# ViT tower on one core: FFN's last maximum in the multiplying pass, signed products a token at a time

## The edit

ScalarE makes the magnitudes |up| of thirds 1 and 2 as it goes through the evictions of the gate matmuls (VectorE makes third 0), and, once scale 3 is known, the rounded magnitudes of all three thirds of `sig` into `gate`. VectorE multiplies the two magnitudes and takes the maximum in one instruction for each third. The signed integers of `sig` are made by ScalarE a token (768 columns) at a time, and the signed product of a token is made by VectorE just ahead of that token's rounding; the first stands between the maximum's last reduce and the reading of the matmul that turns it. The low half of `e_gate` on GpSimd waits for the first token's integers, no longer for the sixth product. ScalarE's last two weight casts wait for `ff_prod` 6. The list scheduler is given 2.1 for "o" in place of 1.2.

```diff
     for s in range(S):
-        part(dve, "o", s, 1.2, s - 1.5, [after(dve, "o", s - 1)])
+        part(dve, "o", s, 2.1 if s else 1.2, s - 1.5, [after(dve, "o", s - 1)])
...
+        up_size = [place_at(ATTN, 2 * S * P), None, h1q]
...
+        up_size[1] = place_at(ATTN + F_AT + 2 * 2048, 2 * S * P)
...
                 pool.wait_ge(ew_hi_set, i + 1)
                 if i == 1:
-                    pool.wait_ge(ff_prod, 6)
+                    pool.wait_ge(o_ready, 1)
                 split(w, hi).then_inc(ew_lo_set, 1)
...
                 nc.scalar.copy(dst, bank(ff_bank(n), 320)).then_inc(ff_kept, 1)
+                if n in (16, 20):
+                    act.wait_ge(up_whole, 1)
+                    c = n // 4 - 3
+                    nc.scalar.activation(up_size[c], whole(up)[:, THIRDS[c]], ACT.Abs).then_inc(size_set, 1)
...
             act.wait_ge(q_third, 1)
-            for sl in THIRDS[1:]:
-                nc.scalar.activation(whole(sig)[:, sl], sig[:, sl], ACT.Copy, scale=qinv[:, 3:4]).then_inc(third_scaled, 1)
+            for sl in THIRDS:
+                nc.scalar.activation(whole(gate)[:, sl], sig[:, sl], ACT.Abs, scale=qinv[:, 3:4]).then_inc(third_scaled, 1)
+            act.wait_ge(third_scaled, 3)
+            for s in range(S):
+                cols = slice(s * P, (s + 1) * P)
+                x, y = (v.rearrange("p (c n) -> p c n", c=6)[:, :, cols] for v in (sig, whole(sig)))
+                nc.scalar.activation(y, x, ACT.Copy, scale=qinv[:, 3:4]).then_inc(third_scaled, 1)
             act.wait_ge(ff_mm, 24)
             nc.scalar.copy(rounded(e_gate_hi), e_gate).then_inc(ew_hi_set, 1)
...
             act.wait_ge(wt_kept, len(WB))
+            act.wait_ge(ff_prod, 6)
             for w, hi in ((rT, rT_hi), (shT, shT_hi)):
                 nc.scalar.copy(rounded(hi), w).then_inc(ew_hi_set, 1)
...
                         nc.vector.tensor_scalar(whole(up), up, qinv[:, 1:2], None, ALU.mult).then_inc(up_whole, 1)
+                        dve.wait_ge(up_whole, 1)
+                        first = whole(up)[:, THIRDS[0]]
+                        nc.vector.scalar_tensor_tensor(out=up_size[0], in0=first, scalar=-1.0, in1=first, op0=ALU.mult, op1=ALU.max).then_inc(up_whole, 1)
...
             for c, sl in enumerate(THIRDS):
                 if c == 0:
-                    link(nc.vector.tensor_scalar(whole(sig)[:, sl], sig[:, sl], qinv[:, 3:4], None, ALU.mult))
-                else:
-                    dve.wait_ge(third_scaled, c)
-                nc.vector.tensor_tensor(sig[:, sl], whole(sig)[:, sl], whole(up)[:, sl], ALU.mult).then_inc(ff_prod, 1)
-            for c, sl in enumerate(THIRDS):
-                dve.wait_ge(ff_prod, 3 + c + 1)
-                m = nc.vector.tensor_reduce(pmax[:, c:c + 1], sig[:, sl], AX.X, ALU.max, apply_absolute_value=True)
-            link(m)
+                    dve.wait_ge(up_whole, 2)
+                    dve.wait_ge(size_set, 2)
+                dve.wait_ge(third_scaled, c + 1)
+                nc.vector.tensor_tensor_reduce(out=gate[:, sl], in0=whole(gate)[:, sl], in1=up_size[c], scale=1.0, scalar=0.0,
+                                               op0=ALU.mult, op1=ALU.max, accum_out=pmax[:, c:c + 1]).then_inc(ff_prod, 1)
+            dve.wait_ge(ff_prod, 6)
             nc.vector.tensor_reduce(gm, pmax[:, 0:3], AX.X, ALU.max).then_inc(gmax_part, 1)
...
+            def product_of(s):
+                cols = slice(s * P, (s + 1) * P)
+                dve.wait_ge(third_scaled, 3 + s + 1)
+                link(nc.vector.tensor_tensor(sig3[:, :, cols], sig3i[:, :, cols], up3i[:, :, cols], ALU.mult))
+
+            product_of(0)
             global_max(4, (fold[:, 1:2], fold[:, 3:4]))
...
             for step, i in TAIL["DVE"]:
                 if step == "o":
+                    if i:
+                        product_of(i)
                     to_integers(sig3[:, :, i * P:(i + 1) * P], 4).then_inc(o_ready, 1)
```

More of the change, by code:

```diff
@@ L700, in bass_vit_tower @@
         gate_q, sig_ready, o_ready = sem("gate_q"), sem("sig_ready"), sem("o_ready")
-        tok_max, sig_made, q_third, third_scaled = sem("tok_max"), sem("sig_made"), sem("q_third"), sem("third_scaled")
-        down_mm, down_read = sem("down_mm"), sem("down_read")
+        tok_max, sig_made, q_third, third_scaled, size_set = (sem("tok_max"), sem("sig_made"), sem("q_third"),
+                                                                  sem("third_scaled"), sem("size_set"))
+        down_mm = sem("down_mm")
         ff_prod, res_read, tail_var, tail_rstd, normed = (sem("ff_prod"), sem("res_read"), sem("tail_var"), sem("tail_rstd"),
@@ L2167, in _ @@
             link(nc.vector.tensor_scalar(fold[:, 3:4], fold[:, 1:2], 1.0 / 32767.0, None, ALU.mult))
+            sig3, sig3i, up3i = (x.rearrange("p (c n) -> p c n", c=6) for x in (sig, whole(sig), whole(up)))
+            def product_of(s):
[3 more added lines that the diff above has]
+            product_of(0)
             global_max(4, (fold[:, 1:2], fold[:, 3:4]))
-            sig3 = sig.rearrange("p (c n) -> p c n", c=6)
             def moments_of(x, s):
```

## The computation

```python
def act_qdq(x):
    qmax = 2.0 ** (ACT_BITS - 1) - 1.0
    scale = jnp.maximum(jnp.max(jnp.abs(x)) / qmax, 1e-12)
    return jnp.clip(jnp.round(x / scale), -qmax - 1.0, qmax) * scale
...
x = act_qdq(x)
up = act_qdq(x @ lpbq_dequant(w_up).T)
gate = act_qdq(x @ lpbq_dequant(w_gate).T)
sig = fixed_qdq_u16(jax.nn.sigmoid(gate))
gate = act_qdq(gate * sig)
o = act_qdq(gate * up)
return o @ lpbq_dequant(w_down).T
...
h = _layernorm(h + _L0_ffn_ref(h, L0_ffn_w_gate, L0_ffn_w_up, L0_ffn_w_down), axis=-1)
h = _layernorm(h + _L1_attn_ref(h, L1_attn_WQ, L1_attn_WK, L1_attn_WV), axis=-1)
h = _layernorm(h + _L1_ffn_ref(h, ...), axis=-1)
```

## The kernel as it stood

| | |
|---|---|
| time, median of 3 runs (lowest to highest) | 491.13 us (488.96 to 491.44) |
| the profiled execution's own time | 492.11 us |
| its span | 490.1 us |
| busy: TensorE matmul, VectorE, ScalarE, GpSimd | 443.9, 332.0, 214.1, 157.7 us |
| chain that ended last, by engine | PE 73%, DVE 15%, ACT 4%, issue 3%, POOL 2% |
| its longest pieces between 346 and 365 us | PE 3.68 (L781), DVE 4.30 (L2159), DVE 4.19 (L2162) |
| ScalarE's cast of `e_gate` to its high half (L1725) | 1.88 us |
| ScalarE's copies of the last two weight batches (L790, at 356.36 us) | 0.66 us |

### One profiled run, no edit

How to read it: one execution, slowest core, us unless ns; L and a number is a source line. 1 busy time by engine, 2 the same in 40 slices (tenths; PEclk the granted TensorE clock), 3 DMA queues, 4 the chain that set the end, 5 groups by cost and what they waited for, 6 DMA issues and landing times.

```text
span 490.1 us, 9430 instructions
## 1 busy us (share of the span) xinstructions
PE 443.9 (91%) x3612; PEld 376.3 (77%) x3612; DVE 332.0 (68%) x788; ACT 214.1 (44%) x431; POOL 157.7 (32%) x128
## 2 busy tenths in 40 slices
PE   4999999999998999789999998885479889999996
PEld 2789999998987979548877886784448549995996
DVE  2466885687588567545478866766997588967533
ACT  1363536636545755213132534256841447541610
POOL 1462236534812950007500360221034000273720
PEclk9999999999999999869999999998699999997999
DMA  8954510000040140023000003920000000000000
GB/s 307 383 158 186 210 63 1 2 0 3 5 168 0 40 156 1 0 86 104 3 5 3 4 1 115 249 95 1 0 0 0 1 1 1 0 3 0 1 23 32
DMA packets 21962, 29.56 MB, mean 60 GB/s; under 512 B 9424, under 2 KB 17520, under 8 KB 21920
## 3 DMA queue, kind: packets, MB, share of 16 engines
q1 hardware_dynamic: 21920, 28.98, 18.1%
HBM read 28.32 MB, written 0.66 MB: 59 GB/s over the span
## 4 chain that ended last, share of the span: by engine, by line
PE 73%; DVE 15%; ACT 4%; issue 3%; POOL 2%; DMA 1%; SPq 1%; DVEq 0%; ACTq 0%; POOLq 0%
PE psum L379 41%; PE psum L1557 4%; PE psum L1398 4%; PE psum L1196 3%; PE psum L1466 3%; PE psum L1171 3%; PE psum L1369 2%; PE psum L1348 2%; PE psum L1480 2%; PE psum L1280 2%; DMA vec_rows<-in_L_tok_ga_ln_kv_b_dram 1%; PE psum L781 1%; PE psum L1532 1%; DVE small L1874 1%; DVE at L1830 1%
## 5 line engine op out<-in xcount | busy, mean ns | idle before, releaser
L379 PE MATMUL psum<-at,at 118*128 118x256 f32 (+7 forms) x1482 | 255.7, 326 | 0.9 <-DVE at L1986 0.4
L379 PEld LDWEIGHTS psum<-at,at 128*128 128x128 f32 (+1 forms) x1482 | 217.9, 189 | 15.5 <-DVE at L1986 1.3
L1053 POOL TENSOR_TENSOR at<-at,at 128x384 fp32r<-128x384 f32 (+6 forms) x46 | 65.8, 1451 | 137.7 <-ACT at L1763 47.6
L1830 DVE TENSOR_TENSOR at<-psum,at 118x512 fp32r<-118x512 f32 x45 | 30.8, 688 | 13.7 <-ACT at L1572 13.2
L1171 PE MATMUL psum<-ident 128*128 128x512 f32 (+3 forms) x62 | 33.5, 666 | 4.2 <-DVE at L2159 3.0
L1095 POOL TENSOR_TENSOR at<-at,at 128x256 f32<-128x256 f32 x28 | 21.2, 758 | 49.6 <-ACT at L1580 49.4
L1635 ACT COPY at<-psum 128x512 f32<-128x512 f32 x36 | 21.0, 584 | 28.5 <-PE psum L379 28.5
L1572 ACT CAST at<-psum 118x512 fp32r<-118x512 f32 x45 | 26.3, 589 | 13.1 <-PE psum L1196 12.1
L1580 ACT COPY at<-psum 128x256 f32<-128x256 f32 x36 | 13.4, 371 | 37.2 <-PE psum L379 37.0
L1196 PE MATMUL psum<-ident,at 128*118 128x128 f32 x180 | 26.8, 273 | 1.5 <-DVE at L1830 1.5
L1070 POOL COPY at<-at 128x1764 f32<-128x1764 f32 x12 | 19.9, 1661 | 25.6 <-DMA at<-in_x_dram 13.0
(11 more groups left out here) (259 smaller groups left out, 705.1 us busy)
## 6 DMA issues: line engine op xcount, KB each, us to landing
at<-in_x_dram SPq DMA_DIRECT2D x6, 2016.0 KB, 9.1
at<-in_L_attn_wq_dram SPq DMA_DIRECT2D x1, 1024.0 KB, 4.8
at<-in_L_attn_wk_dram SPq DMA_DIRECT2D x1, 1024.0 KB, 6.9
at<-in_L_attn_wv_dram SPq DMA_DIRECT2D x1, 1024.0 KB, 4.9
at<-in_L_attn_wo_dram SPq DMA_DIRECT2D x1, 1024.0 KB, 7.8
at<-in_L_ffn_gate_w_dram SPq DMA_DIRECT2D x2, 512.0 KB, 7.5
at<-in_L_ffn_up_w_dram SPq DMA_DIRECT2D x2, 512.0 KB, 8.8
at<-in_L_ffn_down_w_dram SPq DMA_DIRECT2D x1, 1024.0 KB, 8.1
```

The source lines that it names most:

```text
L379: m = pe.matmul(out, rounded(l), rounded(r), start=(n == 0), stop=(n == len(terms) - 1))
L1053: return nc.gpsimd.tensor_tensor(rounded(w), w, rounded(hi), ALU.subtract)
L1830: nc.vector.tensor_tensor(rounded(xT_lo[i % XT][0:CK, :]), bank(i % 2)[0:CK], rounded(xT[i % XT][0:CK, :]), ALU.subtract).then_inc(turned_ ...
```

## On the chip

The kernel now needs 1.6% more time.

The changed kernel took 497.94 us (median of 4 executions, 497.46 to 499.31); the kernel before, in 4 executions, 491.28 us (488.96 to 492.34). The ratio is 1.0161, 95% interval 1.0107 to 1.0215: slower, by 6.7 us on these executions. The size thus depends on the executions; both intervals lie above 1.

What follows compares the result with a forecast made beforehand. The end waits for VectorE between scale 3 and the down projections; 1.7 us gained there, taken back by GpSimd's hold, 3.8 us of products and perhaps the clock: 1.5 us net loss on 491.1, so 492.6 us, range 488.3 to 496.0.

Steps and rivals of the forecast that it cites:

- its main mechanism: Second down projection: GpSimd's 4.52 us for the low half of `e_gate` holds VectorE's second-token rounding until about 367.5 us.
- Two terms behind the first projection: Behind the first down projection: the second starting near 368.6 us against 367.4, and what follows within the 1.5 us net loss.
- one cause ahead of it: Ahead of the first down projection: ScalarE's longer queue, ending near 363 us, sets its start at about 363.0.
- The three fused passes end 3.3 us earlier: Behind scale 3 on VectorE: fused passes cost what products cost, run about 353.4 to 358.2 us; before, the end was 361.5.
- The first down projection starts 1.7 us earlier: TensorE behind scale 3: first down projection starts at about 363.0 us against 364.69, a gain of 1.7 us.
- the first product: First token's product on VectorE, estimated 0.95 us, hides only in part behind the turning matmul and gives back 0.7.
- ScalarE's longer queue: Ahead of the first down projection: three magnitudes, five tokens, the `e_gate` cast and last two weight batches end near 363 us.
- The second down projection starts at about 368.6, against 367.4: TensorE: second down projection starts near 368.6 us, against 367.4 before, as the second token's rounding stands until about 367.5.
- 1.5 us net loss: Whole kernel: what comes behind takes back the 1.7 us gain, leaving 1.5 us net loss on a time of 491.1.
- the products and the lower clock: Among the tokens: VectorE has 3.8 us more of products; TensorE, idle for 3 us, may fall to a lower clock.

## Review

### Why the prediction was wrong

The prediction said 492.6 us, a loss of 1.5, with a range of 488.3 to 496.0; 497.94 was measured. The direction was right and its main mechanism as well. The step that failed is the price of what follows the first down projection: 1.7 us gained up to there and 3.2 lost behind it made the 1.5, and measured were 1.4 gained and 5.0 lost, so 3.6 by the first two profiles. Two terms behind the first projection were too small, and one cause ahead of it was another than forecast. The clock's spread between executions was left out of the sum as well: 3.6 to 4.2 us on 491.1 would make 494.7 to 495.3, and the rest of the 497.94 is not explained by the change's own stretch.

The two marks used below are the clearing of a small tile just ahead of scale 3 (350.45 us in the kernel before) and the first instruction of the attention's mask (389.02 us).

**The main cause of the loss: a GpSimd pass that now holds a rounding of VectorE.** GpSimd's pass over 2048 columns for the low half of `e_gate` used to run under VectorE's maxima. In the changed kernel it starts with the rounding of the second token, and that rounding pass of VectorE took 4.75 us in place of 0.62, ending 0.4 us after GpSimd's; the second down projection started 6.16 us after the first and not 2.67. Moving that one wait in the kernel before, with nothing else of the change, cost 3.4 us between the two marks (41.93 against 38.57) and 4.6 us of the whole (495.54 against 490.91). Taking GpSimd's pass out of the changed kernel, with zeros in place of its result, gave 4.4 to 4.9 us back in the same stretch (37.80 against 42.16 to 42.74) and 3.2 us of the whole (492.92 against 496.13). All the rest of the change together is worth a gain of 0.8 us there (37.80 against 38.57 and 38.61). The Trainium skill, page "SBUF — State Buffer", section "Who interferes with whom", says that a VectorE instruction in a two-port mode and a GpSimd instruction share one pair of ports, and that whichever comes first keeps it to its end. This case's traces agree: a rounding pass ended 0.41 or 0.42 us after GpSimd's whether it was stretched from 0.62 us to 1.06 (beside the short passes at 369 us in the kernel before), from 0.62 to 4.75 (in three profiles of the changed kernel) or from 0.56 to 4.75 (with the moved wait alone). Its end hangs on GpSimd's end and not on how long it ran beside it.

**"The three fused passes end 3.3 us earlier": right.** Counted from the first mark, the reduce behind them started at 7.56 us, and at 11.10 before, a gain of 3.5. Three multiplying passes with their maxima took 4.3 us (357.16 to 361.48), the same as three plain products (4.30). The prediction's own terms, 4.30 us from 353.4, would have ended at 357.7 and not at 358.2; ScalarE's magnitudes then came some 0.3 us later than it had them, which took up half of the slip.

**"The first down projection starts 1.7 us earlier": nearly right, for a wrong reason.** It was 1.4 (12.83 us after the mark, 14.24 before). The forecast gave 0.7 us to the first product and the rest to ScalarE's longer queue. ScalarE was done at 366.12 us and VectorE's first integers only at 366.64, so ScalarE did not decide. What did was TensorE's own queue: its matmuls that compute nothing are released by the fused passes and lasted 5.42 us (5.16 before), and the matmul that turns the maximum stood behind them until 363.97. VectorE waited 1.48 us for it after its product. With the separate maxima behind the products, TensorE had finished that work 2 us ahead of the maximum. ScalarE stood close behind, though: TensorE waits for its copies of the last weights before the first projection, so without that queue the projection could have started at most some 0.5 us earlier (366.12 against 366.64). No run has the changed kernel without those matmuls.

**"The second down projection starts at about 368.6, against 367.4": the first term that was too small.** Counted from the mark it was 2.1 us later than before and not 1.2. The gap between the two projections was forecast at 5.6 us and came out at 6.2, since GpSimd's pass was itself held, to all appearance by the second token's product: its row of 366.79 to 371.88 us lasts 5.09 us where it took 4.52 before, and the product ended at 367.51. The other 0.3 us are the first projection's.

**"1.5 us net loss": the second.** It left 0.3 us for all that follows the second projection's start. That stretch up to the mask took 23.17 us, before 21.66, so 1.5. Without GpSimd's pass it took 22.25, so about 0.6 of it is VectorE's extra products, and 0.9 came with the gap: TensorE stood for 3.33 us, the granted clock was then 0.50 from 372.9 to 375.6 us, and the next two projections took 7.02 us where two at the higher level take 5.34 (two thirds of 8.01). With the wait moved alone TensorE stood for 2.39 us, the granted clock stayed at 1.00 and the two took 5.56. The forecast named the products and the lower clock without a price of their own. The sum of the three stretches is -1.4 + 3.5 + 1.5 = +3.6 us, and 4.0 to 4.2 in two further profiles.

**What the sum didn't have: the clock of the single execution.** Of the 5.7 us between the first two profiles, 3.5 lay ahead of the change's first instruction, 3.6 between the marks, and behind the mask the changed kernel was 1.4 us shorter. The unchanged kernel, profiled a second time, had the same late fall of TensorE's clock as the changed kernel in its first profile, and the changed kernel in its second profile had the early one. So those 3.5 us aren't the change's doing, though the second profile of the kernel before, whose mark was 2.4 us later than in its first, accounts for only 2.4 of them by the place of the fall. Executions at the same mean clock differ by 3.4 us, and the change's own price by the profiles is 3.6 to 4.2. The rest of the 6.7 us measured at first is put down to the clocks of those executions; that is an inference, since only one of them was profiled in each kernel. How often each fall comes in each kernel was not settled.

### What to carry to other kernels

When a pass leaves VectorE's path, look at what used to run under it: a GpSimd pass of 4.5 us held nothing beside one-input maxima and held a rounding from SBUF, the on-chip memory, to SBUF for 4.1 us. That cost 3.4 us where the later start of the pass was the only change and 4.4 to 4.9 in the changed kernel, where all the rest gained 0.8. Matmuls that compute nothing are part of TensorE's queue; when the work they wait for becomes shorter, count whether the one matmul that is needed now stands behind them. And where executions of one kernel differ by several us through the clock, read a change's price between two marks around it, not from two spans.

### What the runs showed of the hardware that was not expected

The hold works both ways. In the changed kernel VectorE's pass with two inputs from SBUF (1.49 us, at 330.89) was still running when a GpSimd pass started that took 5.78 us instead of the 4.63 of the kernel before, and a two-input product took 1.45 us in place of 0.95 beside a pass of GpSimd:

```profile
330.89 1.49 DVE L2151 SCALAR_TENSOR_TENSOR at<-at 128x1280 f32<-128x1280 int32 x1
...
331.11 5.78 POOL L1056 TENSOR_TENSOR at<-at,at 128x2048 fp32r<-128x2048 f32 x1 [12.71 <-ACT at L1718]
...
375.55 1.48 POOL L1056 TENSOR_TENSOR at<-at,at 128x32 fp32r<-128x32 f32 x2 [3.67 <-DVE HA L2210]
...
376.38 1.45 DVE L2189 TENSOR_TENSOR at<-at,at 128x768 f32<-128x768 int32 x1
```

GpSimd's pass ended at 336.89, 4.5 us after VectorE's at 332.38, which is about its whole length, so it hardly moved until then. The product ended at 377.83, 0.8 us after GpSimd's at 377.03, where it takes 0.95 alone. The same section of the Trainium skill names two SBUF inputs as the other case of contention, and these rows agree.

The granted clock was at the lower level for some 17 us in a stretch where TensorE was busy for 39.23 of 40 us, in executions of both kernels, and not in others. With the fall in that later place the mark ahead of scale 3 came later as well: 2.4 us in the kernel before (350.45 to 352.86), 1.8 and 3.7 us in two executions of the changed kernel (350.29 to 352.12 and 353.96), up to as much as the change itself costs.
